# Graph stage of a two-part network kernel: weights ahead of the mask sums, 256 columns of high and low parts

**Profiler page.** One profiled execution on the slowest core, in us unless ns is written; L12 is line 12 of the kernel. 1 busy time (PEld: TensorE's weight loads), 2 busy tenths in 40 slices (PEclk: granted clock), 3 DMA queues, 4 the chain that ended last, 5 costly groups with the idle time before them and its releaser, 6 DMA issues.

```text
span 161.0 us, 3454 instructions; the slowest of 8 cores (159.3 to 161.0 us)
## 1 busy us (share of the span) xinstructions
PE 139.1 (86%) x1108; PEld 112.0 (70%) x1108; DVE 145.6 (90%) x505; ACT 138.7 (86%) x448; POOL 103.1 (64%) x193
## 2 busy tenths in 40 slices
PE   6899999779888888898888888888888998888882
PEld 2379899677666666677767776666667777776760
DVE  2789997678999999999999999999999999999993
ACT  3378234389999999999999999999999999999980
POOL 1203114626777777777887777777777778877771
PEclk9999999969999999999999999999999999999998
DMA  5893000000000000000000000000000000000003
GB/s 69 267 291 144 2 0 4 0 2 0 0 0 4 2 2 0 4 0 2 0 0 4 0 2 0 4 0 2 0 4 0 0 0 2 4 2 0 2 4 130
DMA packets 2709, 3.84 MB, mean 24 GB/s; under 512 B 385, under 2 KB 1538, under 8 KB 2690
## 3 DMA queue, kind: packets, MB, share of 16 engines
q1 hardware_dynamic: 2688, 3.61, 7.8%
q10 hardware_dynamic: 2, 0.00, 0.0%
HBM read 3.08 MB, written 0.52 MB: 22 GB/s over the span
## 4 chain that ended last, share of the span: by engine, by line
ACT 74%; PE 12%; DVE 4%; DMA 3%; POOL 2%; SPq 1%; issue 1%; POOLq 0%; DVEq 0%
ACT v L445 24%; ACT tanh_out L434 23%; ACT vT L450 19%; ACT psum L439 8%; PE psum L322 6%; DMA adj_in<-adj_t 3%; PE psum L332 3%; PE psum L357 1%; POOL rstd L268 1%; POOL rstd L281 1%; DVE u L632 1%; DVE h L561 1%; PE psum L347 1%; DVE stats L492 1%; DVE psum L645 1%
## 5 line engine op out<-in xcount | busy, mean ns | idle before, releaser
L281 POOL TENSOR_TENSOR rstd<-var,minus_half 128x2 f32<-128x2 f32 x120 | 84.0, 700 | 12.9 <-DVE var L651 5.5
L357 PE MATMUL psum<-w,vT 128*128 128x128 f32 x480 | 64.7, 278 | 0.3 <-ACT vT L450 0.3
L357 PEld LDWEIGHTS psum<-w,vT 128*128 128x128 f32 x480 | 59.8, 195 | 0.9 <-ACT vT L450 0.7
L632 DVE SCALAR_TENSOR_TENSOR u<-tanh_out,psum 128x256 f32<-128x256 f32 x116 | 47.8, 412 | 4.5 <-ACT tanh_out L434 0.9
L492 DVE BATCH_NORM_STATS2 stats<-v 128x6 f32<-128x256 f32 x120 | 50.7, 423 | 0.5 <-ACT v L445 0.5
L445 ACT ACTIVATE v<-u 128x256 f32<-128x256 f32 x120 | 49.5, 412 | 1.7 <-DVE u L632 1.7
L450 ACT ACTIVATE vT<-psum 128x256 f32<-128x256 f32 x120 | 44.8, 374 | 1.3 <-PE psum L347 1.2
L434 ACT ACTIVATE tanh_out<-psum 128x256 f32<-128x256 f32 x116 | 44.2, 381 | 0.1
L645 DVE TENSOR_TENSOR psum<-psum,rstd 128x128 f32<-128x128 f32 x120 | 42.4, 354 | 0.5 <-POOL rstd L281 0.3
L347 PE MATMUL psum<-consts,u 128*128 128x128 f32 x240 | 42.7, 281 | 0.0
L373 PE MATMUL psum<-bias,ones 128*128 128x256 bf16 x60 | 17.1, 285 | 14.0 <-DVE psum L645 13.7
(11 more groups left out here) (47 smaller groups left out, 83.6 us busy)
## 6 DMA issues: line engine op xcount, KB each, us to landing
adj_in<-adj_t SPq DMA_DIRECT2D x8, 256.0 KB, 6.6
x<-x SPq DMA_DIRECT2D x4, 128.0 KB, 4.7
out<-x SPq DMA_DIRECT2D x4, 128.0 KB, 1.9
wg<-gnn_weight SPq DMA_DIRECT2D x1, 256.0 KB, 7.0
consts<-columns SPq DMA_DIRECT2D x1, 193.0 KB, 6.8
bias<-part SPq DMA_DIRECT2D x3, 0.2 KB, 1.7
ffn_bias<-rows ACTq DMA_DIRECT2D x1, 0.5 KB
```

The lines of the kernel that those rows point to most:

```text
L281: nc.gpsimd.tensor_tensor(rstd[:, c], var[:, c], minus_half[:, 0:TPC], ALU.pow)\
L357: last = nc.tensor.matmul(h_ps[c][:, t, :], vT[:, c, t, :], w2[:, :], start=(own_banks or t == 0), stop=(own_banks or t == TPC - 1))
L632: nc.vector.scalar_tensor_tensor(out=u[:, c], in0=tanh_out[:, c], scalar=TANH_SHARE, in1=h0[:, c] if step == 0 else h_ps[c], op0=ALU.mult, ...
```

**Old kernel.**

- time, median of 3 runs: 163.05 us (162.69 to 163.22)
- the profiled execution: its time, span of its slowest core: 162.79 us, 161.0 us
- busy: TensorE matmul, VectorE, ScalarE, GpSimd: 86%, 90%, 86%, 64%
- granted TensorE clock on the profiled core, mean: 0.984
- chain that ended last: ScalarE, TensorE, VectorE: 74%, 12%, 4%
- adjacency: from issue to landing, median of 8 transfers: 6.6 us
- relation weights (256 KB): from issue to landing: 7.0 us

**Reference program.**

```python
def _L0_gnn_ref(x, adj, relation, weight, bias):        # R = 4 relations
    rel_ids = jnp.arange(1, weight.shape[0] + 1, dtype=relation.dtype)
    masks = (relation[None] == rel_ids[:, None, None, None]).astype(x.dtype)
    h = jnp.einsum('rbnm,bmd->rbnd', masks, x)
    y = jnp.einsum('rbnd,rdo->bno', h, weight)
    return y + bias

def step(h, _):                                          # 30 of these
    h = h + 0.01 * jnp.tanh(h)
    h = h * jax.nn.sigmoid(h)
    h = _layernorm(h, ln_w, ln_b)
    h = jnp.einsum('bsc,dc->bsd', h, W) + b
    return (h, None)

x = x + _L0_gnn_ref(_layernorm(x, axis=-1), L0_gnn_adj, adj, L0_gnn_weight, L0_gnn_bias)
x = x + _L0_ffn_ref(_layernorm(x, axis=-1), L0_ffn_ln_w, L0_ffn_ln_b, L0_ffn_W, L0_ffn_b)
```

**Modification.** The product with the weights is moved ahead of the mask sums. VectorE only subtracts the mean (`centre_x`), TensorE turns the tile (`turn_x`) and multiplies it by all four relations' weights in one product of 512 columns (`weigh_x`), and the inverse root of the variance is applied when the product is split into float16, by ScalarE for the high part and VectorE for the low part. The scale of the split comes from the largest absolute weight, found on the chip. In the mask sums the mask tile is held as TensorE's weights and the high and low parts stream by side by side; `add_x` adds the two halves of the result in two passes. The weights and the identity are loaded through ScalarE's queue at the start, and the orders of work on all engines are rewritten. WARM_UP counts products on ones at the start.

```diff
 
-    WARM_UP = 12
+    WARM_UP = 5
...
+        xc = sb("xc", [P, B, T, D])
+        xT = sb("xT", [P, B, T, D])
+        xw = sb("xw", [P, B, T, R, 2, D], F16)
...
-            sp.dma_start(wg[:, :, :], gnn_weight).then_inc(s_wg, 16)
...
+            act.dma_start(ident[:, :], identity).then_inc(s_ident, 16)
+            act.dma_start(wg[:, :, :], gnn_weight).then_inc(s_wg, 16)
...
+            def turn_x(b, half):
+                pe.wait_ge(s_xc, b * HALVES + half + 1)
+                if b == 0 and half == 0:
+                    pe.wait_ge(s_ident, 16)
+                if b > 0:
+                    pe.wait_ge(s_xT, (b - 1) * HALVES + half + 1)
+                for i in range(half * HT, (half + 1) * HT):
+                    last = nc.tensor.transpose(xT_ps[half][:, i - half * HT, :], xc[:, b, i, :], ident[:, :])
+                last.then_inc(s_xT_ps, 1)
+            def turn_w_most():
+                pe.wait_ge(s_w_most, 1)
+                nc.tensor.matmul(most_ps, w_most.broadcast_to([P, P]), ident[:, :], start=True, stop=True)\
+                    .then_inc(s_most_ps, 1)
+            def weigh_x(b, i):
+                pe.wait_ge(s_xT, b * HALVES + i // HT + 1)
+                if b == 0 and i == 0:
+                    pe.wait_ge(s_wg, 16)
+                if b > 0:
+                    pe.wait_ge(s_lo, (b - 1) * T + i + 1)
+                nc.tensor.matmul(xw_ps[i], xT[:, b, i, :], wg[:, :, :], start=True, stop=True).then_inc(s_xw, 1)
+            def sum_masks(c, half):
                 b = c // CPB
-                for half in halves:
-                    if half == 0 and c >= 1:
-                        pe.wait_ge(s_hT[c - 1], r + 1)
-                    if half == 0 and c == CPB and r == R - 1:
-                        pe.wait_ge(s_bias, 1)
-                        pe.wait_ge(s_prep_dve, 2)
-                    if c < CPB:
-                        pe.wait_ge(s_masks[c], half * R + r + 1)
-                    elif half == 0:
-                        pe.wait_ge(s_masks[c], r + 1)
-                    for part_of_x, written in ((x_hi, s_hi), (x_lo, s_lo)):
-                        pe.wait_ge(written, b * HALVES + half + 1)
-                        for i in range(half * HT, (half + 1) * HT):
-                            last = nc.tensor.matmul(hT_ps[r], part_of_x[:, b, i, :], masks[:, c, r, i, :],
-                                                    start=(i == 0 and part_of_x is x_hi),
-                                                    stop=(i == T - 1 and part_of_x is x_lo))
+                if c == C - 1 and half == 0:
+                    pe.wait_ge(s_bias, 1)
+                    pe.wait_ge(s_prep_dve, 2)
+                for t in range(TPC):
+                    for i in range(half * HT, (half + 1) * HT):
+                        if t == 0:
+                            pe.wait_ge(s_lo, b * T + i + 1)
+                        for r in range(R):
+                            if c < CPB and t == 0 and i == half * HT:
+                                pe.wait_ge(s_masks[c], half * R + r + 1)
+                            if c >= CPB and t == 0 and i == 0:
+                                pe.wait_ge(s_masks[c], r + 1)
+                            one = masks[:, c, r, i, t * P:(t + 1) * P]
+                            first = half == 0 and t == 0 and i == 0 and r == 0
+                            final = half == HALVES - 1 and t == TPC - 1 and i == T - 1 and r == R - 1
+                            last = nc.tensor.matmul(sum_ps[c][:, t], one, xw[:, b, i, r],
+                                                    start=first, stop=final)
                 if half == HALVES - 1:
-                    last.then_inc(s_h_sum[c], 1)
-            def times_weights(c, r):
-                pe.wait_ge(s_hT[c], r + 1)
-                for t in range(TPC):
-                    last = nc.tensor.matmul(y_ps[c][:, t, :], hT[:, c, r, t * P:(t + 1) * P], wg[:, r, :],
-                                            start=(r == 0 and t == 0), stop=(r == R - 1 and t == TPC - 1))
-                if r == R - 1:
                     last.then_inc(s_y, 1)
...
             pe.wait_ge(s_ones, 3)
             keep_clock(WARM_UP)
-            for half in range(HALVES):
-                for r in range(R):
-                    sum_masks(0, r, [half])
-            for r in range(R):
-                sum_masks(1, r, range(HALVES))
-            pe.wait_ge(s_wg, 16)
-            for r in range(R):
-                times_weights(0, r)
+            turn_x(0, 0)
+            turn_w_most()
+            weigh_x(0, 0)
+            turn_x(0, 1)
+            for i in range(1, T):
+                weigh_x(0, i)
+            sum_masks(0, 0)
+            sum_masks(0, 1)
+            sum_masks(1, 0)
+            turn_x(1, 0)
+            turn_x(1, 1)
+            sum_masks(1, 1)
+            for i in range(T):
+                weigh_x(1, i)
             prepare_w2()
-            for r in range(R):
-                sum_masks(2, r, range(HALVES))
-            for r in range(R):
-                times_weights(1, r)
-            sum_masks(3, 0, range(HALVES))
-            for r in range(R):
-                times_weights(2, r)
-            for r in range(1, R):
-                sum_masks(3, r, range(HALVES))
-            for r in range(R):
-                times_weights(3, r)
+            for c in range(CPB, C):
+                for half in range(HALVES):
+                    sum_masks(c, half)
...
-            def high_part(half):
+            def copy_xT(b, half):
                 own = slice(half * HT, (half + 1) * HT)
-                act.wait_ge(s_xn, half + 1)
-                nc.scalar.activation(x_hi[:, 0, own], xn[:, 0, own], ACT.Identity,
-                                     scale=SPLIT_SCALE).then_inc(s_hi, 1)
-            def copy_h(c, r):
-                act.wait_ge(s_h_sum[c], r + 1)
-                nc.scalar.activation(hT[:, c, r, :], hT_ps[r], ACT.Identity,
-                                     scale=1.0 / SPLIT_SCALE).then_inc(s_hT[c], 1)
+                act.wait_ge(s_xT_ps, b * HALVES + half + 1)
+                nc.scalar.activation(xT[:, b, own], xT_ps[half], ACT.Identity).then_inc(s_xT, 1)
+            def high_part(b, i):
+                act.wait_ge(s_xw, b * T + i + 1)
+                act.wait_ge(s_rstd_per_unit, b * HALVES + i // HT + 1)
+                nc.scalar.activation(xw[:, b, i, :, 0, :], xw_ps[i], ACT.Identity,
+                                     scale=rstd_per_unit[:, b, i:i + 1]).then_inc(s_hi, 1)
...
-            high_part(0)
+            copy_xT(0, 0)
             convert(0, 0)
+            copy_xT(0, 1)
+            high_part(0, 0)
+            high_part(0, 1)
             convert(0, 1)
-            high_part(1)
+            high_part(0, 2)
+            high_part(0, 3)
             convert(1, 0)
             convert(1, 1)
-            for r in range(R):
-                copy_h(0, r)
+            copy_xT(1, 0)
+            copy_xT(1, 1)
             convert(2, 0)
-            copy_h(1, 0)
             convert(2, 1)
-            copy_h(1, 1)
-            copy_h(1, 2)
+            for i in range(T):
+                high_part(1, i)
             convert(3, 0)
-            copy_h(1, 3)
             convert(3, 1)
-            for r in range(R):
-                copy_h(2, r)
             step_tanh(0, 0)
             step_silu(0, 0)
-            copy_h(3, 0)
             step_tanh(1, 0)
-            copy_h(3, 1)
             step_silu(1, 0)
-            copy_h(3, 2)
             step_tanh(2, 0)
-            copy_h(3, 3)
             step_silu(2, 0)
...
-            def normalise_x(b, half):
+            def centre_x(b, half):
+                own = slice(half * HT, (half + 1) * HT)
+                nc.vector.tensor_tensor(xc[:, b, own], x1[:, b, own], over_features(st1[:, b, own, 1]), ALU.subtract)\
+                    .then_inc(s_xc, 1)
+            def most_of_w():
+                dve.wait_ge(s_wg, 16)
+                nc.vector.tensor_reduce(w_most[:, :], wg[:, :, :], AXIS.XY, ALU.max, apply_absolute_value=True)\
+                    .then_inc(s_w_most, 1)
+            def choose_unit():
+                dve.wait_ge(s_most_ps, 1)
+                nc.vector.tensor_reduce(all_most[:, :], most_ps, AXIS.X, ALU.max).then_inc(s_all_most, 1)
+                dve.wait_ge(s_all_most, 1)
+                nc.vector.tensor_scalar(unit[:, :], all_most[:, :], 1e-30, 1.0 / PRODUCT_RANGE, ALU.max, ALU.mult)\
+                    .then_inc(s_unit, 1)
+                dve.wait_ge(s_unit, 1)
+                nc.vector.reciprocal(per_unit[:, :], unit[:, :]).then_inc(s_per_unit, 1)
+            def scaled_rstd(b, half):
+                dve.wait_ge(s_per_unit, 1)
                 dve.wait_ge(s_rstd1, b * HALVES + half + 1)
-                for j in range(half * HT, (half + 1) * HT):
-                    last = nc.vector.tensor_scalar(xn[:, b, j], x1[:, b, j], st1[:, b, j, 1:2],
```

(147 more changed lines are left out.)

**Outcome.** The kernel now needs 7.9% more time.

The changed kernel takes 175.81 us (median of 9 runs) against 162.9 us (median of 10): a ratio of 1.0792, 95% interval 1.0779 to 1.0806, or 12.9 us more. The prediction was 168.3 us with a range of 164.8 to 171.3.

What follows compares the result with a forecast made beforehand. TensorE was taken to set the pace until 25.07 us, then VectorE, GpSimd and ScalarE in turn. VectorE's 10.6 us added less 4.7 removed, net about 6, shifts the end, taken as 5.3: 168.3 us, range 164.8 to 171.3.

Steps and rivals of the forecast that it cites:

- What bounds the kernel before, and that TensorE gains little: Ahead of the recurrence: TensorE sets the pace until 25.07 us; mask products stay, weight products cost the same, transposes add 1.7 us.
- The added work of VectorE: Ahead of the recurrence: 4.7 us of normalising and split go, 10.6 us of new work come, net plus 6 us.
- The single prices: VectorE's new instructions: centrings and second additions about 0.42 us each, low parts about 0.65 us each, scale about 2 us.
- Laid out in its new program order ... VectorE is never idle long: VectorE up to chunk 3's compares: weights awaited until about 5 us, little idling, compares end near 28.5 instead of 21.92 us.
- From chunk 2's addition to chunk 3's h0: First rotation: chunk 2's addition starts near 31 instead of 25.17 us, and chunk 3's h0 follows 6.5 us after it.
- The other side: Ahead of 31.47 us: new VectorE work falls into some 9 us of idle time, giving about 161.5 us; chance of faster 0.1.

**Why the prediction had the direction and less than half of the size.**

**The main cause.** The changed kernel is 12.9 us slower because VectorE, which goes through its program in order, reaches the first step of the recurrence late: on the slowest core chunk 3's h0, behind which the two kernels differ by only 0.3 us, starts at 43.89 in place of 31.47 us. Of these 12.42 us, 6.55 us are more work on VectorE and 5.87 us more idle time of VectorE inside that program. By place, 6.85 us lie behind the start of chunk 2's compares, the same within 0.2 us on all eight cores (4.91 us of work, 1.94 us of idle time), and 5.57 us ahead of it (1.64 us of work, 3.93 us of idle time; by the median of the cores this part is 4.2 us). Three measurements show it. With the eight low parts and the second additions left out, the kernel took 171.16 us and h0 came 4.83 us earlier. With the addition and normalising of chunk 1 put back among the first steps, and no work added or taken away, it took 174.15 us and the stretch from chunk 2's compares to h0 was 1.79 us shorter. With both, and with 12 products on ones at the start, the scale a constant and chunk 2's adjacency converted first, it took 166.17 us, and 9.44 of the 12.42 us were back. The rest, about 3 us, was not traced to a cause by a run.

**What bounds the kernel before, and that TensorE gains little (right in the main).** The prediction said that TensorE sets the pace before the change until 25.07 us, that the 128 mask products stay, that the weight products cost as much as before and that eight transposes add some 1.7 us. In the trace TensorE is busy 30.85 us up to chunk 3's h0, against 28.85 us before. Only 5 products on ones stand in the first sum, for 2.3 us, and 12 in the second, for 5.0 us, so TensorE's other work grew by 4.7 us: the weight products took 9.3 in place of 7.8 us, as some of them ran at half rate, the transposes 1.9 us, and the product that spreads the largest weight 0.8 us, which was not in the sum. The sums of chunks 0 to 2 did come before VectorE asked for them and bought nothing: VectorE added chunk 2 at 36.62 us with no wait at that row.

**The added work of VectorE (right).** About 6 us were forecast, 6.55 us were measured. The single prices were a little low: a low part took 0.746 us against an estimate of 0.65, an addition pass 0.479 us against 0.42. The first reads PSUM, which the 0.68 us addition that it was estimated from does not; whether that is the reason was not tried. The Trainium skill, in "VectorE: DVE Perf Modes", section "The TRN2 errata", gives an elementwise float32 instruction on two tensors (N+151)/0.96 ns, 691 ns at 512 elements; the traces agree within 2% for the addition of the bias (680 ns before, 690 ns after).

**"Laid out in its new program order ... VectorE is never idle long" (the step that failed).** It put the end of chunk 3's compares near 28.5 us; it was 34.2 us. VectorE is idle 9.81 us up to chunk 0's u, against 5.12 us before. Three things ahead of chunk 2's compares make it so. The weights were taken to land at about 5 us and landed at 6.5 on the slowest core (at 4.65 to 4.95 us on four others, where h0 still came at 41.2 to 42.5 us), and x itself landed 0.9 us later there. TensorE ran at half its rate until about 12 us (its weight loads stand 0.85 us apart until 11.7 us and 0.43 us from 12.3 us on): the first weight product took 1.71 us where later ones take 0.86; 12 products on ones in place of 5 brought h0 forward by 1.70 us and the time to 174.05 us. The turned x of the second graph waits on TensorE behind 48 mask products until 18.83 us, and chunk 2's conversions stood behind it on ScalarE; taking them first took the wait away on all eight cores and brought 1.46 us, with a time of 174.18 us. A fourth stands behind them: from chunk 2's compares to chunk 3's h0 VectorE waits 4.03 us for GpSimd and ScalarE, where it waited 2.12 us before (0.25 us of it for TensorE), since less other work stands between a result and its use; with chunk 1's addition and normalising put back there it waited 2.35 us. The prediction followed VectorE's instructions one after another and did not follow the same way the engines that it waits for.

**Two costs that look alike and are not.** With the scale a constant, VectorE lost a wait of 1.8 us and 1.3 us of work at the head of its program, and h0 moved by 0.1 us and the time by 0.24 us, no more than chance: the path up to 21 us ran through TensorE's and ScalarE's orders, and VectorE waited for them and for x instead. The first four low parts lie on the same stretch, and without them chunk 2's compares started 0.34 us earlier on the slowest core, which is within the scatter as well; the other four, behind it, are paid nearly in full, with the second additions 4.5 of 4.7 us. The Trainium skill says, in "Perfetto Trace Analysis", section "Optimization Strategy", that a kernel can have regimes with different most-contended engines, and that the gaps of the engine within its regime are what to look at; the traces agree, with the seam at chunk 2's compares (20.98 us).

**From chunk 2's addition to chunk 3's h0 (off by a little).** 6.5 us were forecast, 7.27 us measured (36.62 to 43.89), against 6.30 us before (25.17 to 31.47): each of its two additions now takes two passes of 0.48 us. The recurrence behind it was taken as unchanged; it changed by 0.3 us.

**The other side.** The way to a faster kernel was that the new work falls into VectorE's idle time, taken as some 9 us ahead of chunk 3's h0; the trace before has 7.61 us. The opposite came: the idle time grew too, to 13.48 us.

**What to carry to other kernels.**

Where an engine takes its program in order and hands over into a loop, price a change by walking through all the engines' programs together up to that point: here the added work explains 6.55 us and the new waits in the order 5.87 us. Before taking work off such an engine, find its last long wait ahead of the seam. Here that was the wait for chunk 2's adjacency: VectorE's own work and its wait for the weights in front of it (3 us of low parts; 3.1 us of wait and search) gave back nothing that can be told from scatter, work behind it gave back 4.5 of 4.7 us, and a change of order there 1.8 us. What sets that wait on the other engines did count (1.8 and 1.6 us of time). And a product moved from the middle of this kernel to its start was paid at the rate that TensorE had there, 1.71 in place of 0.86 us. Where the cores differ, as here by 2.7 us at h0, look at all of them before reading a difference of 1 us.

**What the runs showed of the hardware.**

TensorE ran at half its rate at the start of the changed kernel while the profile's granted clock read full (1.00). The five products on ones took about 0.43 us each, and the first weight product 1.71 us for two records of 512 columns, 0.86 us each; later records took 0.43 us. The windows of the changed kernel between 4 and 14 us read a clock of 1.00 all the same:

```profile
4.00:7.00 3.00, 0.69 (x2) 0.29 (x2) 1.17 (x4) 0.39 (x1) 0.72 (x1) 1.00 0.90 245
7.00:10.00 3.00, 2.72 (x6) 1.58 (x7) 2.83 (x13) 0.63 (x1) 0.80 (x1) 1.00 0.94 290
10.00:14.00 4.00, 4.00 (x11) 1.86 (x11) 2.08 (x6) 2.96 (x6) 0.00 (x0) 1.00 0.84 278
```

With 12 products on ones ahead, the first weight product took 0.86 us in the chain, both records together. The two rates stand as 1 to 2, like the levels of 1.2 and 2.4 GHz. The Trainium skill, in "TensorE: Matmul & The Clock Gate", section "Part 1: The HAM clock gate", calls the throttled state the default, which activity releases, with 426.7 ns for 512 columns in it and 215.7 ns out of it; the trace agrees with the first figure on the products on ones (0.43 us), and the longer run on ones is what brought the full rate forward here.

How far a load on a second queue delays the first is not shown. With weights and identity issued on ScalarE's queue, VectorE's first instruction on x started at 3.78 us on the profiled core and at 2.91 us before, but the cores spread from 3.24 to 3.97 us and from 2.81 to 3.60 us, with medians 0.3 us apart, and no run took the loads away.

Of the work ahead of the recurrence, what hung on loads and on TensorE's rate differed between the cores of one execution by up to 2.7 us, and the stretch from chunk 2's compares to chunk 3's h0, in which the DMA engines are almost idle (share 0.01), by 0.02 us (22.90 to 22.92 us).
